# An LSTM recurrence over 512 steps with AdaLN and expert stages between the steps: zeros ahead of narrow input products, wide products and filling in every step

## The chip, the cores and the metric

One Trainium2 chip, 8 cores, one program on all of them. The time is device microseconds of the slowest core, from one launch; a number of runs gives a median. TensorE's clock has two levels, 1.2 and 2.4 GHz; the profile shows the granted share of the full one as PEclk (0.50 is 1.2 GHz, 1.00 is 2.4). The engines are PE (TensorE's matmuls), PEld (its weight loads), DVE (VectorE), ACT (ScalarE), POOL (GpSimd) and SP (SyncE, which issues DMAs).

## The reference

Four layers over x of shape (4, 512, 256), each added to x, each a conditioned mixer and a feed-forward part. The second layer's mixer is an LSTM whose state feeds the rest, and it sets the order of the kernel.

```python
x = x + _L0_ffn_ref(_L0_cond_ref(x, cond, ...))   # AdaLN with low-rank factors; 8 experts, top 2
x = x + _L1_ffn_ref(_L1_cond_ref(x, cond, ...))   # LSTM; 2 shared and 8 routed experts, top 2
x = x + _L2_ffn_ref(_L2_cond_ref(x, cond, ...))   # tanh mixer; 8 dense experts, top 2
x = x + _L3_ffn_ref(_L3_cond_ref(x, cond, ...))   # low-rank mixer; shared and selected experts
...
def _L1_cond_ref(x, h0, Wx, Wh, b):
    ...
    x_proj = jnp.einsum('ntd,df->ntf', x, Wx) + b
    def step(carry, xp_t):
        prev_h, prev_c = carry
        h_bar = xp_t + prev_h @ Wh
        i = jax.nn.sigmoid(h_bar[:, 0:Hdim])
        f = jax.nn.sigmoid(h_bar[:, Hdim:2 * Hdim])
        o = jax.nn.sigmoid(h_bar[:, 2 * Hdim:3 * Hdim])
        g = jnp.tanh(h_bar[:, 3 * Hdim:4 * Hdim])
        next_c = f * prev_c + i * g
        next_h = o * jnp.tanh(next_c)
        return ((next_h, next_c), next_h)
    ...
    _, hs = jax.lax.scan(step, (h0, c0), xs)
```

The state h has Hdim = 256 values, and a step has 1024 gates.

## The kernel before, in words

Two cores share a batch row. Each runs the whole recurrence of its row, 512 steps, and owns half of the tokens for everything behind it: 115, 78 and 63 tokens in three chunks, with a window of steps for each, (0, 230), (230, 386) and (386, 512). The first part (four tiles of 128 tokens: the first layer and the inputs of the gates, which go to the SBUF tile XP) runs before and within the opening, steps 0 to 229. While the steps of the second window run, chunk 0 does its experts and the later layers; chunk 1 does so over the third; chunk 2 follows the last step, with no step left beside it.

Work between the steps is cut into slots by a plan made ahead of time (`opening_plan`, `chunk_plan`): each engine's program walks through the same list, and at every slot calls `step(t)` and then the slot's pieces of other work. The opening has 227 slots and three bare steps behind them. It holds the tiles 1 to 3, 144 "set" pieces (weights split into a high and a low half in fp16: DVE's line L1026 does one piece), 64 "row" pieces (`factor_column`, L1542: fp32 products with one column that need a new weight block each), and a few "mat", "late" and "misc" pieces.

A step on TensorE: the inputs of the gates are put into three PSUM banks, LGA, LGB and LGO, by a product with the identity IDH (L1603, start=True; each waits on l_gate until ScalarE has read the bank of the step before). XP is laid out by (gate, half, t), so the 6, 6 and 4 columns of a step lie 1024 bytes apart in SBUF. Then come 16 products of the low weights (`low`, L1582: they wait for l_hi, the high half of h) and 16 of the high ones (`high`, L1592: they wait for l_lo, the low half). 12 of each are for LGA and LGB, the last ones for LGO. DVE sums the halves of each bank (L1039), ScalarE takes the tanh (TG, L792; TOG, L794), DVE makes the cell (L1044), ScalarE its tanh (TC, L797), and DVE the new h (H, L1052, one instruction for each of 2 chunks), its full value (L1053) and its low half (L1055).

From step 230 on (`t >= WINDOWS[0][1]`), a product is made wide: its result goes to 16 copies, 16 columns apart, in the bank (`wide`), with the last product of a bank kept narrow; the identity writes 16 copies of the inputs as well (96, 96 and 64 columns). Nobody reads the copies. And in the slots from step 230 on, `idle` adds matmuls with no use (L1623, 384 columns at most each) after the slot's other work. `streamed` adds up the columns of the slot's work, and `idle_columns` fills up to FILL columns or FILL_TIME, fp32 columns counted four times. The fill writes LGA with start=True, so it waits until ScalarE has read that bank.

Of the kernel before, what the change touches and what calls it, by code (L numbers as in the profile page):

```python
# [6 lines left out]
F16 = mybir.dt.float16  # L7
# [9 lines left out]
P = 128  # L17
# [321 lines left out]

COPIES = 16
FILL, FILL_TIME = 1024, 1120

def streamed(part, items):
# [31 lines left out]
def adaln_lstm_moe(nc, a, out, split):  # L377
    with ExitStack() as ctx:
        def sb(name, shape, dt=F32):
            return ctx.enter_context(nc.sbuf_tensor(name, shape, dt))  # L380
# [59 lines left out]
        HC, HID = sb("HC", [P, 2 * C]), sb("HID", [P, 2 * C])  # L440
        LB0, HBT = sb("LB0", [P, GC]), sb("HBT", [P, C])

        XP = sb("XP", [P, T * GC * 2], F16)
        HT = [sb(f"HT{i}", [P, C * WINDOWS[0][1]]) for i in range(2)]
        H16 = [sb(f"H16{i}", [P, C * 2], F16) for i in range(2)]
# [251 lines left out]
        def _(g):  # L697
            G.memset(IDF[:, :], 0.0).then_inc(s_gen, 1)
            G.memset(IDH[:, :], 0.0).then_inc(s_gen, 1)
            G.memset(PW[:, :], -0.5).then_inc(s_gen, 1)  # L700
            G.iota(IOTA[:, :], [[1, E]], base=0, channel_multiplier=0, allow_small_or_imprecise_dtypes=True).then_inc(s_gen, 1)
            g.wait_ge(s_gen, 4)
            G.affine_select(out=IDF[:, :], in_=IDF[:, :], compare_op=ALU.not_equal, fill=1.0, base=0,
                            pattern=[[-1, P]], channel_multiplier=1).then_inc(s_gen, 1)
            G.affine_select(out=IDH[:, :], in_=IDH[:, :], compare_op=ALU.not_equal, fill=1.0, base=0,
# [237 lines left out]
        def _(dve):  # L943
# [25 lines left out]
            V.tensor_scalar(LNX[:, :], LNX[:, :], SM[0:1, 0:1], SM[0:1, 2:3], ALU.subtract, ALU.mult)  # L969
            done(s_ln)  # L970

            dve.wait_ge(s_gen, 6)
            V.tensor_scalar(IDS[:, :], IDH[:, :], S, None, ALU.mult)

            dve.wait_ge(s_h, 2 * C)
# [533 lines left out]
        def _(pe):  # L1509
# [6 lines left out]
                        i += 1  # L1516
                return ins

            pe.wait_ge(s_gen, 6)
            pe.wait_ge(s_ln, 2)  # L1520
            for c in range(C):
                ins = PE.transpose(LGA[:, c:c + 1], LNX[0:1, c * P:(c + 1) * P], IDF[0:1, 0:1])
# [36 lines left out]
            def step(t):  # L1559
                n = t + 1  # L1560
                h = H16[t % 2]
                if t % P == 0 or t == AHEAD:

                    pe.wait_ge(d_free, d_at(*((("tile", 1), "xq") if t == AHEAD else (("tile", t // P), "xp")), GC - 1) + 1)

                def wh(w, c, pos):
                    m = GATE_AT[pos]
                    o = OFF["Wh_ifo"] + c * 768 + m * P if m < 6 else OFF["Wh_g"] + c * 256 + (m - 6) * P
                    return w[:, o:o + P]

                def wide(bank, k, c, w, copies):

                    dst = bank[:, :].rearrange("p (j w) -> p j w", w=16)[:, 0:copies, 2 * k:2 * k + w]
                    return dst, h[:, 2 * c:2 * c + w].unsqueeze(1).to_broadcast([P, copies, w])

                def low(bank, at, m, c):
                    for k in range(m):
                        if t >= WINDOWS[0][1]:
                            dst, src = wide(bank, k, c, 1, COPIES)
                        else:  # L1580
                            dst, src = bank[:, 2 * k:2 * k + 1], h[:, 2 * c:2 * c + 1]
                        ins = PE.matmul(dst, wh(WL, c, at + k), src, start=False, stop=False)  # L1582
                    return ins

                def high(bank, at, m, c):
                    for k in range(m):
                        last = c == C - 1 and k == m - 1
                        if t >= WINDOWS[0][1] and not last:
                            dst, src = wide(bank, k, c, 2, COPIES)
                        else:  # L1590
                            dst, src = bank[:, 2 * k:2 * k + 2], h[:, 2 * c:2 * c + 2]
                        ins = PE.matmul(dst, wh(WH, c, at + k), src, start=False, stop=last)  # L1592
                    return ins

                for (bank, at, m), read in zip(GATES3, l_gate):
                    if t:
                        pe.wait_ge(read, t)
                    inputs = XP[:, :].rearrange("p (q t) -> p q t", t=T)[:, 2 * at:2 * (at + m), t]
                    dst = bank[:, 0:2 * m]
                    if t >= WINDOWS[0][1]:  # L1600
                        dst = bank[:, 0:16 * COPIES].rearrange("p (j w) -> p j w", w=16)[:, :, 0:2 * m]
                        inputs = inputs.unsqueeze(1).to_broadcast([P, COPIES, 2 * m])
                    PE.matmul(dst, IDH[:, :], inputs, start=True, stop=False)  # L1603

                for c in range(C):
                    pe.wait_ge(l_hi[c], n)
                    for gates in GATES3[0:2]:
                        low(*gates, c)
                pe.wait_ge(l_lo, n)
                for gates, ready in zip(GATES3[0:2], l_pre):  # L1610
                    high(*gates, 0)
                    high(*gates, 1).then_inc(ready, 1)
                for c in range(C):
                    low(*GATES3[2], c)
                high(*GATES3[2], 0)
                high(*GATES3[2], 1).then_inc(l_pre[2], 1)

# [368 lines left out]
            for tile, others in OPENING:  # L1986
# [3 lines left out]
                for kind, k in others:  # L1990
# [12 lines left out]
                    elif kind == "mat" and k % 4 == 1:  # L2003
                        factor_rows(k // 4)
                    elif kind == "mat" and k % 4 == 2:
                        matrix(k // 4)
            for q in range(NQ):
                slot.until(WINDOWS[q][1])
                chunk(q, slot if q < NQ - 1 else none)
# [123 lines left out]
```

## Time and profile before

| | |
|---|---|
| runs | 1146.46, 1147.48, 1152.43 us, median 1147.48 |
| the profiled execution | 1150.81 us, span on its slowest core (core 5) 1148.9 us |
| spans of the 8 cores | 1136.4 to 1148.9 us, median of a die 1142.3 and 1142.9 us |
| mean granted clock | 0.738 (core 5) to 0.758 |
| busy on core 5 | PE 92%, PEld 79%, DVE 77%, ACT 51%, POOL 2% of the span |
| opening, 58.9 to 500.6 us | granted clock 0.50 |

The table's last row is a stretch of core 5, the core that all rows below come from where none is named. PE's 92% is a sum of pipelined matmuls, and says that TensorE is hardly ever empty, not that it is the bound. A step is read from timelines: a row is a start, a length, an engine, a line and an operation, out<-in; xN joins N instructions of one form into one row, whose length runs from the first's start to the last's end. In a square bracket stands the idle time before the row, and who ended it.

### The profile page before, as it was taken

The numbers are of one execution on the slowest core, as the hardware profiler recorded it, in microseconds if no ns is written. First come the engines' busy times: TensorE is split into PE (matmuls) and PEld (weight loads), VectorE is DVE, ScalarE is ACT, GpSimd is POOL, SyncE is SP. The second block draws the span as 40 slices with busy tenths as digits, with TensorE's granted clock in tenths as the row PEclk, the third lists the DMA queues.
The fourth block names the chain that finished last, engine by engine and source line by source line (L and its number), as shares of the span: only waits on it lengthen the run. The fifth ranks groups of instructions, "written<-read, shape, count | busy, mean of one in ns | idle before, by whom it ended". The sixth has DMA issues, their size and how long they took to land.

```text
span 1148.9 us, 56663 instructions; the slowest of 8 cores (1136.4 to 1148.9 us)
## 1 busy us (share of the span) xinstructions
PE 1054.1 (92%) x22382; PEld 910.8 (79%) x22382; DVE 883.3 (77%) x6977; ACT 581.9 (51%) x3226; POOL 22.6 (2%) x41
## 2 busy tenths in 40 slices
PE   6599989999998999899999999999999999998886
PEld 2378887888888888778899998887899988776774
DVE  1688888888888888877788888777778888777355
ACT  1354555566455555644665664433466663334541
POOL 1001000000000210000000000000000000000000
PEclk9555555555555555567999999888699999897687
DMA  9402354544366554334645343202046655213810
GB/s 273 152 3 71 98 161 143 173 148 164 102 196 194 165 181 132 116 100 122 196 123 150 104 123 113 75 5 76 3 132 184 187 177 147 77 48 110 261 32 3
DMA packets 100855, 144.17 MB, mean 125 GB/s; under 512 B 7746, under 2 KB 72930, under 8 KB 100589
## 3 DMA queue, kind: packets, MB, share of 16 engines
q1 hardware_dynamic: 100109, 139.64, 39.8%
q8 instruction: 175, 2.87, 1.0%
q0 software_dynamic: 480, 0.92, 0.3%
q14 instruction: 91, 0.75, 0.2%
HBM read 114.58 MB, written 25.43 MB: 122 GB/s over the span
## 4 chain that ended last, share of the span: by engine, by line
PE 69%; DVE 11%; issue 10%; ACT 6%; DMA 1%; SPq 1%; DVEq 1%; POOL 0%; POOLq 0%
PE LGA L1582 8%; PE DP L1670 8%; PE LGA L1592 8%; PE LGB L1582 6%; PE LGB L1592 6%; PE LGO L1582 5%; PE AP L1542 5%; PE LGO L1592 4%; PE AP L1670 4%; PE LGA L1603 4%; PE LGB L1603 4%; DVE H L1052 3%; PE LGO L1603 3%; DVE LGO L1039 2%; ACT TOG L794 2%
## 5 line engine op out<-in xcount | busy, mean ns | idle before, releaser
L792 ACT ACTIVATE TG<-LGA 128x3 f32<-128x3 f32 x512 | 89.2, 174 | 437.9 <-DVE LGA L1039 433.1
L1582 PE MATMUL LGA<-H,WL 128*128 128x16 f16 (+1 forms) x3072 | 206.4, 175 | 18.6 <-DVE H L1052 4.4
L1582 PEld LDWEIGHTS LGA<-H,WL 128*128 128x128 f16 x3072 | 168.3, 102 | 67.7 <-DVE H L1052 45.5
L1052 DVE SCALAR_TENSOR_TENSOR H<-TOG,TC 128x1 f16<-128x1 f32 x1024 | 147.9, 164 | 77.4 <-ACT TC L797 34.9
L1582 PE MATMUL LGB<-H,WL 128*128 128x16 f16 (+1 forms) x3072 | 197.9, 173 | 0.0
L797 ACT ACTIVATE TC<-DC 128x1 f32<-128x1 f32 x1024 | 168.4, 202 | 5.0
L1592 PE MATMUL LGA<-H,WH 128*128 128x2 f16 (+1 forms) x3072 | 158.1, 173 | 1.2 <-DVE H L1055 0.9
L1582 PEld LDWEIGHTS LGB<-H,WL 128*128 128x128 f16 x3072 | 156.8, 100 | 0.0
L1603 PE MATMUL LGA<-XP,IDH 128*128 128x96 f16 (+1 forms) x512 | 136.2, 266 | 17.0 <-ACT TG L792 7.7
L1592 PE MATMUL LGB<-H,WH 128*128 128x2 f16 (+1 forms) x3072 | 150.4, 171 | 1.3 <-issue 1.3
L1044 DVE SCALAR_TENSOR_TENSOR WORK<-TG 128x2 f32<-128x2 f32 x1024 | 142.3, 158 | 5.3
L1603 PE MATMUL LGB<-XP,IDH 128*128 128x96 f16 (+1 forms) x512 | 137.6, 269 | 0.0
L1582 PE MATMUL LGO<-H,WL 128*128 128x16 f16 (+1 forms) x2048 | 128.9, 173 | 0.0
L1039 DVE TENSOR_REDUCE LGA<-LGA 128x3 f32<-128x6 f32 x512 | 86.8, 170 | 50.0 <-PE LGA L1592 38.2
L1592 PE MATMUL LGO<-H,WH 128*128 128x2 f16 (+1 forms) x2048 | 123.9, 170 | 1.2 <-issue 1.2
L1603 PE MATMUL LGO<-XP,IDH 128*128 128x64 f16 (+1 forms) x512 | 121.8, 238 | 1.7
L1592 PEld LDWEIGHTS LGA<-H,WH 128*128 128x128 f16 x3072 | 116.6, 101 | 3.5 <-DVE H L1055 1.4
L1592 PEld LDWEIGHTS LGB<-H,WH 128*128 128x128 f16 x3072 | 117.5, 100 | 1.4 <-issue 1.4
L1039 DVE TENSOR_REDUCE LGO<-LGO 128x2 f32<-128x4 f32 x512 | 87.0, 170 | 17.7 <-PE LGO L1592 1.4
L1055 DVE TENSOR_TENSOR H<-HT,H 128x2 f16<-128x2 f32 x512 | 84.2, 164 | 17.9
L1603 PEld LDWEIGHTS LGA<-XP,IDH 128*128 128x128 f16 x512 | 67.7, 132 | 37.1 <-ACT TG L792 27.4
L794 ACT ACTIVATE TOG<-LGO 128x2 f32<-128x2 f32 x512 | 88.6, 173 | 16.1 <-DVE LGO L1039 1.4
(309 smaller groups left out, 2502.0 us busy)
## 6 DMA issues: line engine op xcount, KB each, us to landing
EW<-split_weights SPq DMA_DIRECT2D x244, 256.0 KB, 3.7
EW<-in_stream SPq DMA_DIRECT2D x48, 512.0 KB, 4.1
split_weights<-EW SPq DMA_DIRECT2D x48, 512.0 KB, 5.4
EW<-in_factors SPq DMA_DIRECT2D x32, 256.0 KB, 4.6
EW<-in_factors SPq DMA_DIRECT2D x8, 512.0 KB, 12.7
EW<-in_resident SPq DMA_DIRECT2D x7, 512.0 KB, 14.2
XP<-split_weights SPq DMA_DIRECT2D x8, 256.0 KB, 6.1
EW<-in_tmpw SPq DMA_DIRECT2D x6, 256.0 KB, 7.9
```

The lines of the kernel that those rows point to most:

```text
L792: A_.activation(TG[:, 4 * c:4 * c + 3], (LGA, LGB)[c][:, 8:11], ACT.Tanh, scale=1.0 / 128).then_inc(l_gate[c], 1)
L794: A_.activation(TOG[:, :], LGO[:, 8:10], ACT.Tanh, scale=1.0 / 128).then_inc(l_gate[2], 1)
L797: A_.activation(TC[:, c:c + 1], DC[:, c:c + 1], ACT.Tanh, scale=0.5).then_inc(l_tanh[c], 1)
L1039: V.tensor_reduce(bank[:, 8:8 + m], bank[:, 0:2 * m].rearrange("p (m v) -> p m v", v=2), AX.X, ALU.add).then_inc(summed, 1)
L1044: V.scalar_tensor_tensor(WORK[:, 2 * c:2 * c + 2], TG[:, 4 * c:4 * c + 2], 1.0, TG[:, 4 * c + 2:4 * c + 4], ALU.add, ALU.mult, accum_out=D ...
L1052: V.scalar_tensor_tensor(h16[:, c, 0:1], TOG[:, c:c + 1], 1.0, TC[:, c:c + 1], ALU.add, ALU.mult).then_inc(l_hi[c], 1)
L1055: V.tensor_tensor(h16[:, :, 1], hv, h16[:, :, 0], ALU.subtract).then_inc(l_lo, 1)
L1542: ins = PE.matmul(AP_[1][:, b * R + rr:b * R + rr + 1], src[:, b * P:(b + 1) * P], HID[:, C + c:C + c + 1], start=row_ == 0 and b == 0, st ...
L1582: ins = PE.matmul(dst, wh(WL, c, at + k), src, start=False, stop=False)
L1592: ins = PE.matmul(dst, wh(WH, c, at + k), src, start=False, stop=last)
L1603: PE.matmul(dst, IDH[:, :], inputs, start=True, stop=False)
L1670: return PE.matmul(dst, l_, r_, start=start and j == 0, stop=stop and j == 3 * len(terms) - 1)
```

## The change

Three things. The products (but the last of each bank) and the identity are wide in all 512 steps. The identity is now two instructions a bank: the first writes zeros over the 96, 96 or 64 columns, from a new SBUF tile ZERO that lies in one piece (96 columns, cleared by POOL at the start), with start=True; the second adds the step's 6, 6 or 4 inputs in place, start=False. That is 1536 matmuls more. And `idle` is called in the opening's 227 slots too, with FILL and FILL_TIME lowered from 1024 and 1120 to 960 and 864. Fill matmuls go from 109 to 585. In the opening, 88 slots get 864 columns, 61 (all with a row piece) 832, 25 get 288, 15 others 96 to 800, and 38 none.

```diff
--- before.py
+++ after.py
@@ -339,7 +339,7 @@
 
 
 COPIES = 16
-FILL, FILL_TIME = 1024, 1120
+FILL, FILL_TIME = 960, 864
 
 
 def streamed(part, items):
@@ -440,6 +440,7 @@
         HC, HID = sb("HC", [P, 2 * C]), sb("HID", [P, 2 * C])
         LB0, HBT = sb("LB0", [P, GC]), sb("HBT", [P, C])
 
+        ZERO = sb("ZERO", [P, 6 * COPIES], F16)
         XP = sb("XP", [P, T * GC * 2], F16)
         HT = [sb(f"HT{i}", [P, C * WINDOWS[0][1]]) for i in range(2)]
         H16 = [sb(f"H16{i}", [P, C * 2], F16) for i in range(2)]
@@ -698,8 +699,9 @@
             G.memset(IDF[:, :], 0.0).then_inc(s_gen, 1)
             G.memset(IDH[:, :], 0.0).then_inc(s_gen, 1)
             G.memset(PW[:, :], -0.5).then_inc(s_gen, 1)
+            G.memset(ZERO[:, :], 0.0).then_inc(s_gen, 1)
             G.iota(IOTA[:, :], [[1, E]], base=0, channel_multiplier=0, allow_small_or_imprecise_dtypes=True).then_inc(s_gen, 1)
-            g.wait_ge(s_gen, 4)
+            g.wait_ge(s_gen, 5)
             G.affine_select(out=IDF[:, :], in_=IDF[:, :], compare_op=ALU.not_equal, fill=1.0, base=0,
                             pattern=[[-1, P]], channel_multiplier=1).then_inc(s_gen, 1)
             G.affine_select(out=IDH[:, :], in_=IDH[:, :], compare_op=ALU.not_equal, fill=1.0, base=0,
@@ -969,7 +971,7 @@
             V.tensor_scalar(LNX[:, :], LNX[:, :], SM[0:1, 0:1], SM[0:1, 2:3], ALU.subtract, ALU.mult)
             done(s_ln)
 
-            dve.wait_ge(s_gen, 6)
+            dve.wait_ge(s_gen, 7)
             V.tensor_scalar(IDS[:, :], IDH[:, :], S, None, ALU.mult)
 
             dve.wait_ge(s_h, 2 * C)
@@ -1516,7 +1518,7 @@
                         i += 1
                 return ins
 
-            pe.wait_ge(s_gen, 6)
+            pe.wait_ge(s_gen, 7)
             pe.wait_ge(s_ln, 2)
             for c in range(C):
                 ins = PE.transpose(LGA[:, c:c + 1], LNX[0:1, c * P:(c + 1) * P], IDF[0:1, 0:1])
@@ -1575,7 +1577,7 @@
 
                 def low(bank, at, m, c):
                     for k in range(m):
-                        if t >= WINDOWS[0][1]:
+                        if True:
                             dst, src = wide(bank, k, c, 1, COPIES)
                         else:
                             dst, src = bank[:, 2 * k:2 * k + 1], h[:, 2 * c:2 * c + 1]
@@ -1585,7 +1587,7 @@
                 def high(bank, at, m, c):
                     for k in range(m):
                         last = c == C - 1 and k == m - 1
-                        if t >= WINDOWS[0][1] and not last:
+                        if True and not last:
                             dst, src = wide(bank, k, c, 2, COPIES)
                         else:
                             dst, src = bank[:, 2 * k:2 * k + 2], h[:, 2 * c:2 * c + 2]
@@ -1596,11 +1598,10 @@
                     if t:
                         pe.wait_ge(read, t)
                     inputs = XP[:, :].rearrange("p (q t) -> p q t", t=T)[:, 2 * at:2 * (at + m), t]
-                    dst = bank[:, 0:2 * m]
-                    if t >= WINDOWS[0][1]:
+                    if True:
                         dst = bank[:, 0:16 * COPIES].rearrange("p (j w) -> p j w", w=16)[:, :, 0:2 * m]
-                        inputs = inputs.unsqueeze(1).to_broadcast([P, COPIES, 2 * m])
-                    PE.matmul(dst, IDH[:, :], inputs, start=True, stop=False)
+                        PE.matmul(dst, IDH[:, :], ZERO[:, 0:2 * m * COPIES].rearrange("p (j w) -> p j w", j=COPIES), start=True, stop=False)
+                    PE.matmul(bank[:, 0:2 * m], IDH[:, :], inputs, start=not (True), stop=False)
 
                 for c in range(C):
                     pe.wait_ge(l_hi[c], n)
@@ -2004,6 +2005,9 @@
                         factor_rows(k // 4)
                     elif kind == "mat" and k % 4 == 2:
                         matrix(k // 4)
+                half, full = streamed(("tile", tile[0]), PLAN["tile", tile[0]][tile[1]]) if tile else (0, 0)
+                full += sum({"row": 4 * 4, "mat": 4 * 512, "misc": 64}.get(kind, 0) for kind, _ in others)
+                idle(slot.t - 1, idle_columns(half, full))
             for q in range(NQ):
                 slot.until(WINDOWS[q][1])
                 chunk(q, slot if q < NQ - 1 else none)
```

Lines of the changed kernel are 1 or 2 higher: the zeros are L1603, the narrow inputs L1604, the low products L1584, the high ones L1594, the fill L1624, the row L1544.

TensorE's order in a row slot of the opening, before (AP is the bank of the row products, HID their column, EW their weights):

```order
L1592 MATMUL LGO<-H,WH 128x2 x4
L1542 MATMUL AP<-HID,EW 128x1 x2
L1603 MATMUL LGA<-XP,IDH 128x6 [waits l_gatea]
L1603 MATMUL LGB<-XP,IDH 128x6 [waits l_gateb]
L1603 MATMUL LGO<-XP,IDH 128x4 [waits l_gateo]
L1582 MATMUL LGA<-H,WL 128x1 [waits l_hia]
```

and of the change:

```order
L1594 MATMUL LGO<-H,WH 128x2
L1544 MATMUL AP<-HID,EW 128x1 x2
L1624 MATMUL LGA<-WH,IDH 128x384 [waits l_gatea]
L1624 MATMUL LGA<-WH,IDH 128x384
L1624 MATMUL LGA<-WH,IDH 128x64
L1603 MATMUL LGA<-ZERO,IDH 128x16x6 [waits l_gatea]
L1604 MATMUL LGA<-XP,IDH 128x6
L1603 MATMUL LGB<-ZERO,IDH 128x16x6 [waits l_gateb]
L1604 MATMUL LGB<-XP,IDH 128x6
L1603 MATMUL LGO<-ZERO,IDH 128x16x4 [waits l_gateo]
L1604 MATMUL LGO<-XP,IDH 128x4
L1584 MATMUL LGA<-H,WL 128x16 [waits l_hia]
```

Between the row products and the next step's low products now stand a fill of 832 columns and six identities instead of three.

TensorE's order in an empty slot of chunk 0, ahead of step 332, before (128x16x6 is 16 copies of 6 columns):

```order
L1592 MATMUL LGO<-H,WH 128x2
L1623 MATMUL LGA<-WH,IDH 128x384 [waits l_gatea]
L1623 MATMUL LGA<-WH,IDH 128x384
L1623 MATMUL LGA<-WH,IDH 128x256
L1603 MATMUL LGA<-XP,IDH 128x16x6 [waits l_gatea]
L1603 MATMUL LGB<-XP,IDH 128x16x6 [waits l_gateb]
L1603 MATMUL LGO<-XP,IDH 128x16x4 [waits l_gateo]
```

and of the change:

```order
L1594 MATMUL LGO<-H,WH 128x2
L1624 MATMUL LGA<-WH,IDH 128x384 [waits l_gatea]
L1624 MATMUL LGA<-WH,IDH 128x384
L1624 MATMUL LGA<-WH,IDH 128x96
L1603 MATMUL LGA<-ZERO,IDH 128x16x6 [waits l_gatea]
L1604 MATMUL LGA<-XP,IDH 128x6
L1603 MATMUL LGB<-ZERO,IDH 128x16x6 [waits l_gateb]
L1604 MATMUL LGB<-XP,IDH 128x6
L1603 MATMUL LGO<-ZERO,IDH 128x16x4 [waits l_gateo]
L1604 MATMUL LGO<-XP,IDH 128x4
```

The fill is 160 columns shorter, and the wide inputs have become zeros followed by narrow inputs.

## Rows read from the trace of the kernel before

**Rows 1.** The page, section 2: tenths of full clock in 40 slices of the span.

```profile
PEclk9555555555555555567999999888699999897687
```

**Rows 2.** Windows, DVE's H line L1052 alone: start:end, length, busy (count), PEclk, DMA share, GB/s.

```profile
58.90:500.60 441.70, 64.22 (x458) 0.50 0.44 136
...
541.20:695.00 153.80, 25.13 (x167) 1.00 0.47 138
```

**Rows 3.** Timelines of DVE, PEld and PE, opening, one step: start, length, instruction.

```profile
302.38 0.17 DVE L1039 TENSOR_REDUCE LGA<-LGA 128x3 f32<-128x6 f32 x1
...
303.26 0.29 DVE L1052 SCALAR_TENSOR_TENSOR H<-TOG,TC 128x1 f16<-128x1 f32 x2
...
302.55 0.93 PEld L1542 LDWEIGHTS AP<-HID,EW 128*128 128x128 f32 x4
...
303.43 0.17 PE L1603 MATMUL LGA<-XP,IDH 128*128 128x6 f16 x1
...
303.51 0.22 PE L1582 MATMUL LGA<-H,WL 128*128 128x1 f16 x3
...
303.88 0.32 PE L1592 MATMUL LGA<-H,WH 128*128 128x2 f16 x6
```

**Rows 4.** Timeline of PE, expert stage, one step at 2.4 GHz.

```profile
621.86 0.30 PE L1592 MATMUL LGA<-H,WH 128*128 128x32 f16 x6
```

**Rows 5.** Timelines of DVE and PE, opening, a plain step.

```profile
79.96 0.26 DVE L1052 SCALAR_TENSOR_TENSOR H<-TOG,TC 128x1 f16<-128x1 f32 x2 [0.19 <-ACT TC L797]
...
80.18 0.24 PE L1582 MATMUL LGA<-H,WL 128*128 128x1 f16 x3 [0.31 <-DVE H L1052]
```

**Rows 6.** Waits of DVE, opening, then 500.6 to 1052.8: us, times, longest.

```profile
DVE LGA L1039 <- PE LGA L1592: 5.5, 15, 1.0
...
DVE LGA L1039 <- PE LGA L1592: 31.9, 87, 0.9
```

**Rows 7.** Timelines of PE and DVE, two filled steps of chunk 1.

```profile
1024.68 0.61 PE L1623 MATMUL LGA<-WH,IDH 128*128 128x384 f16 x3 [0.54 <-ACT TG L792]
1025.12 0.33 PE L1603 MATMUL LGA<-XP,IDH 128*128 128x96 f16 x1
...
1025.55 0.26 PE L1582 MATMUL LGA<-H,WL 128*128 128x16 f16 x3
...
1026.66 1.04 PE L1623 MATMUL LGA<-WH,IDH 128*128 128x384 f16 x3
1027.49 0.35 PE L1603 MATMUL LGA<-XP,IDH 128*128 128x96 f16 x1
...
1027.94 0.26 PE L1582 MATMUL LGA<-H,WL 128*128 128x16 f16 x3
...
1025.10 0.26 DVE L1052 SCALAR_TENSOR_TENSOR H<-TOG,TC 128x1 f16<-128x1 f32 x2 [0.19 <-ACT TC L797]
...
1027.11 0.29 DVE L1052 SCALAR_TENSOR_TENSOR H<-TOG,TC 128x1 f16<-128x1 f32 x2
```

**Rows 8.** Windows, DVE's weight-splitting line L1026 alone, opening.

```profile
58.90:500.60 441.70, 81.69 (x144) 0.50 0.44 136
```

**Rows 9.** Windows, the row line L1542 alone, opening: PE, then PEld.

```profile
58.90:500.60 441.70, 63.23 (x256) 59.59 (x256) 0.50 0.44 136
```

**Rows 10.** Timeline of PEld on core 0: fp32 weight loads at 2.4 GHz.

```profile
530.89 0.52 PEld L1826 LDWEIGHTS DP<-GTT,RB 10*128 10x128 f32 x4
```

**Rows 11.** Windows, fill line L1623 alone, where the opening passes into chunk 0.

```profile
505.20:509.80 4.60, 2.07 (x6) 0.57 (x6) 0.50 0.35 105
509.80:514.00 4.20, 0.21 (x1) 0.10 (x1) 0.98 0.44 129
```

**Rows 12.** Windows, all engines (PE, PEld, DVE, ACT, POOL), behind the opening.

```profile
500.60:1052.80 552.20, 541.16 (x12364) 470.66 (x12363) 441.08 (x3723) 280.36 (x1695) 3.99 (x6) 0.92 0.37 110
808.90:838.70 29.80, 29.45 (x611) 25.94 (x611) 21.70 (x188) 14.77 (x89) 1.26 (x2) 0.63 0.07 20
```

**Rows 13.** Waits of the whole span.

```profile
PE LGA L1522 <- DVEq L945: 6.2, 1, 6.2
```

## The prediction

> **What bounds the kernel now.** I went from the slices of the span to stage windows, then to the steps inside a stage, then to the waits. The slices [rows 1] show TensorE's granted clock at half speed (1.2 GHz of its 2.4) over the first 16 of 40, almost up to the end of the opening at 500 us, and mostly at full speed behind it. So it looks as if more than a third of the time were there for a faster clock to win. The windows of the H instruction, two to a step, say otherwise [rows 2]: the opening's 229 steps take 441.7 / 229 = 1.93 us each at 1.2 GHz, and the expert stage's 83.5 steps take 153.8 / 83.5 = 1.84 us at 2.4 GHz, with far more tile work. The recurrence hardly feels the clock.
>
> Why, shows one step [rows 3], with a factor row and a weight-splitting piece in it. H starts at 303.26, the low products at 303.51, the high ones at 303.88. They wait for VectorE's l_lo, about 0.6 after H, not for TensorE. Six products take 0.32 there, and 0.30 at 2.4 GHz with 32 columns each [rows 4]. So the step is a ring of VectorE and ScalarE round a TensorE that issues its products no faster at the higher clock. In a plain step the first low product starts 0.22 after H (79.96 to 80.18 [rows 5]). TensorE enters only where it comes later, and then with some 0.07 to spare: the low products (12 at about 26 ns, 0.31) must be through by 0.6. How often it enters, tells VectorE's wait for the high products [rows 6]: 5.5 us in 15 steps of the whole opening, but 31.9 us in 87 steps behind it. What the change can win in the opening by a faster TensorE is thus small; more lies behind it.
>
> **The terms.** The sum is against the profiled execution, 1150.8 us; the median of the three runs, 1147.5, is 0.3% below it.
>
> *Wide products in the opening.* Six high products take 0.30 with 32 columns at 2.4 GHz [rows 4] and 0.32 with 2 columns at 1.2 [rows 3]; three low ones with 16 columns take 0.26 at either clock (1025.55 and 1027.94 [rows 7]). Price 0.
>
> *Zeros and narrow inputs.* Wide identities of inputs take 0.43 together at 2.4 GHz (1025.12 to 1025.55) and 0.45 at 1.2 (1027.49 to 1027.94) [rows 7]. That the clock changes nothing says that they wait for their source, which lies strided in SBUF, rather than stream. The zeros lie side by side. The fills, whose source does so too, stream three matmuls of 1024 columns in 0.44 at 2.4 (1024.68 to 1025.12) and in 0.83 at 1.2 (1026.66 to 1027.49): 0.43 and 0.81 ns a column. 256 zero columns by that are 0.11 and 0.21, and the three narrow identities 0.08 (303.43 to 303.51 [rows 3]): I take 0.20 and 0.30 for all six. From above the wide products bound the strided write: 32 columns fit in 26 ns, so 256 in 0.21, and 0.30 for the six at 2.4 GHz. The far end, zeros as slow as inputs (0.51), is a rival below. The Trainium skill (PSUM — Partial Sum Buffer, Specifications (TRN2)) says that any non-contiguous access pattern slows matmuls significantly, and the zeros still write 16 strided pieces; by it alone the far end would hold, while the row of the wide products speaks against it.
>
> *Opening, a filled step at 2.4 GHz.* The fill waits for ScalarE's first tanh of the step, and began 0.45 before H (1026.66 against 1027.11 [rows 7]). 864 columns take 0.37, the identities 0.20: done 0.12 after H, inside the 0.22. Hidden. That cover is the wait for H itself; at 1.2 GHz it is gone: 0.70 + 0.30 − 0.45 = 0.55 after H, 0.33 late, 0.26 with the spare taken off.
>
> *Late steps of the opening at the higher clock.* The 5.5 us of 15 steps [rows 6] come from tile work and fp32 matmuls, whose streaming halves. I take −4 (0 to −5.5).
>
> *Plain steps.* A step with a piece (0.57, 144 of them [rows 8]) waits for VectorE at any clock. The other 85 may gain the 0.02 by which a high product's end comes earlier: −1.5 (0 to −7, if all 229 gain 0.03).
>
> *Row steps.* 64 steps hold four fp32 weight loads (256 in all, 59.6 us [rows 9]), 0.93 at 1.2 GHz (302.55 [rows 3]); with only 10 rows of contraction, on another core, four took 0.52 at 2.4 [rows 10]. They start 0.17 behind the reduce (302.38 to 302.55), H 0.88 behind it. Now 0.17 + 0.52 + 832 columns 0.36 + 0.20 − 0.88 = 0.37 after H: 0.15 late, of which spare and the piece on VectorE hide most. I take 0.03 × 64 = +2 (0 to +6).
>
> *Cold spells in the opening.* 38 of the 227 slots and the 3 bare steps get no fill, in some 25 groups; they hold fp32 work or short stages; I expect the clock to fall in some and to come back within a step or two of filled work. So it did where the plan passes from opening to windows: wide steps with fills ran at 0.50 from 505.2 and at 0.98 from 509.8 [rows 11]. 25 cold filled steps × 0.26 = +6. From below 0 (never falls), from above the rival of a clock that stays down.
>
> *Steps at 1.2 GHz behind the opening.* Their time follows from the mean granted clock [rows 12]: (1 − 0.92) × 2 × 552.2 = 88 us, some 36 steps of 2.4 us (the filled one at 1027.11 is 0.83 − 0.22 late [rows 7]). Each identity set is 0.15 shorter, each full fill by 160 columns, 0.13: −0.28 × 36 = −10 at most. Less fill can let the clock fall where it held, and not every step is bound by TensorE: I take −6 (−10 to −2).
>
> *Late steps there at 2.4 GHz.* The filled step at 1025.10 has its first product at 1025.55, 0.45 after H [rows 7]; 0.23 off the identities brings it back to 0.22. Of the 87 waits [rows 6], the 1.2 GHz steps above taken out, I give this to 16: × 0.2 = −3 (−4 to −1).
>
> *At nothing:* POOL's memset of 96 columns and the raised counts of s_gen lie in the first 6.2 us, in which TensorE waits for VectorE's queue [rows 13]. The last chunk, after step 511, has neither step nor fill: 0. DMAs, VectorE and ScalarE issue what they issued. The idle's new wait on l_gate is one that the identity behind it had anyway; what now queues behind it is the identity alone.
>
> Sum: −4 − 1.5 + 2 + 6 − 6 − 3 = −6.5, so 1144.3 for this execution and **1141.0** for the median.
>
> **The rivals.**
> (a) *The ring eats it.* The two terms behind the opening come at their small ends, −2 and −1 instead of −6 and −3: the sum is −0.5, about 1147; with 40 cold filled steps in the opening instead of 25 it is +3.4, 1151. For it: 1.93 against 1.84 in [rows 2]. Chance 0.26.
> (b) *Slower: the clock falls and stays down in the row stretches.* A cold row step has 0.17 + 0.93 + 832 × 0.81 ns = 0.68, + 0.30 − 0.88 = 1.20 after H, 0.9 late; mixed two to one with plain ones, 0.48 a step. The sum without cold spells is −12.5, so 26 such steps decide. 60 of them are +29, together +16: about 1164. For it: stretches behind the opening that have fills and wide products fall as low as 0.63 [rows 12]. Against: [rows 11]. Chance 0.13.
> (c) *Zeros as slow as inputs.* 0.31 more a step: a filled plain step at 2.4 GHz gets its first product 0.43 after H, 0.15 late with the spare off, 88 plain ones × 0.15 = 13; row steps 64 × 0.31 = 20; and the gains behind the opening mostly go, +6: with the sum of −6.5 that is +32.5, about 1180. Against: [rows 4]. Chance 0.05.
> (d) *The change doesn't do what it says, the opening stays at 1.2 GHz.* 88 plain steps × 0.26 + 64 × 0.9 = 81 in place of the +6, and the −4 is gone: +72.5, about 1220. Against: [rows 11]. Chance 0.02.
> (e) *Hardly a cold step.* The opening's +6 goes, its late steps give the full −5.5, the later ones −10 and −3: −5.5 − 1.5 + 2 − 10 − 3 = −18, about 1129. Chance 0.18. The forecast keeps 0.36.
>
> **The numbers.** A measurement of this kernel can tell about 0.5%, 5.7 us, from no change; the forecast lies just beyond, at −6.5. Faster: all of (e) and 0.26 of the forecast's 0.36, 0.44. Within: the other 0.10 and (a), 0.36. Slower: (b), (c), (d), 0.20. The range runs from just under (e), 1127, where plain steps gain a little more, to just over (b), 1165, and leaves out (c), (d) and the tails. The forecast's own, with its terms at mixed ends, is 1135 to 1146.
>
> **What would show it.** Right: the opening's granted clock near 0.9 instead of 0.50, with its steps still at 1.91 to 1.95 us; the wait of the reduce for the products down from 31.9 to about 22 behind the opening; the six identities in 0.20 to 0.30; no more than some 25 opening steps at 1.2 GHz with a fill. Wrong: a zero identity of 0.15 a bank (c), long stretches of rows at 0.50 with steps of 2.5 us (b), or an opening of 1.87 us a step, which would say that the clock gives the ring more than the expert stage shows.

## The result and the profile after

The changed kernel takes 1160.24 us (median of 20 runs), the kernel before 1151.45 in its 20: ratio **1.0059**, 95% interval 1.0038 to 1.0079. (Two of the changed kernel's 20 executions, at 1170 us, were in a slower state with a lower clock, and the ratio leaves them out.) By the ratio it is slower by some 7 us where 6.5 less were forecast. The profiled execution took 1163.42 us; its slowest core (core 4) has a span of 1161.2, the other cores 1139.6 to 1160.8.

The page of the changed kernel, the row that answers to [rows 1], and the queue that brings instructions (packets, MB, share of the DMA engines; 175 packets and 2.87 MB before):

```profile
PEclk9689899899899787888999999897889999987887
...
q8 instruction: 191, 3.13, 1.1%
```

The clock did what the change is made for: the opening stands at 8 and 9 tenths where it stood at 5. The windows of H on core 4, opening and behind, as in [rows 2]:

```profile
58.20:517.50 459.30, 62.55 (x458) 0.89 0.44 132
517.50:1066.50 549.00, 82.40 (x564) 0.93 0.37 111
```

229 steps in 459.3 us are 2.01 us each, at 0.89 of the clock; before, they took 1.93 at 0.50. VectorE's waits for the high products in the two stretches, as in [rows 6]:

```profile
DVE LGA L1041 <- PE LGA L1594: 24.7, 41, 1.9
...
DVE LGA L1041 <- PE LGA L1594: 31.1, 78, 2.8
```

24.7 us instead of 5.5 in the opening, and 31.1, as much as before, behind it. What TensorE was late for is in its own waits, opening only. "issue" stands for a wait that nothing in the profile explains:

```profile
PE LGA L1584 <- issue: 3.3, 3, 1.7
PE LGB L1584 <- issue: 3.1, 5, 1.2
...
PE LGB L1604 <- issue: 1.9, 1, 1.9
PE LGA L1594 <- issue: 1.8, 2, 1.2
PE LGO L1594 <- issue: 1.0, 1, 1.0
...
PE LGO L1603 <- issue: 0.2, 1, 0.2
```

They sum to 11.3 us. The kernel before had, in its opening on core 5:

```profile
PE LGB L1592 <- issue: 1.3, 1, 1.3
...
PE LGA L1582 <- issue: 0.4, 1, 0.4
```

To see it over all cores I sorted each core's steps by their rows in the timelines. A step is "waiting" if TensorE waited in it for over 0.15 us with releaser "issue"; else it is at 1.2 or 2.4 GHz by the granted clock at its first low product. The length of those steps minus that of the same steps before, in us, mean of 8 cores of one execution each (number of steps in brackets):

```
                 waiting      1.2 GHz, row   1.2 GHz, other   2.4 GHz        sum
opening         +6.7 (8.9)    +4.6 (6.9)     +3.8 (23.9)      -7.5 (189.4)  +7.7
behind it       +5.4 (9.1)     -             -1.8 (34.5)      -4.7 (238.4)  -1.0
```

The last chunk adds 0.8 (93.4 to 94.2): 7.5 us, against some 7 measured. Without the first column the change would be 4.6 us faster. That column is net of the waits that the kernel before had too; the waits themselves rise by 11.2 us a core, from 3.7 to 14.9. Compared core by core, with nothing taken off, the waiting steps come to +14.8 and those at 2.4 GHz to −8.3 and −6.8: the sums of the two rows stay, the parts are good to some 2 us.

One such wait, core 4, TensorE, start and length:

```profile
371.20 0.51 PE L1624 MATMUL LGA<-WH,IDH 128*128 128x384 f16 x3
371.55 0.20 PE L1603 MATMUL LGA<-ZERO,IDH 128*128 128x96 f16 x1
371.59 0.17 PE L1604 MATMUL LGA<-XP,IDH 128*128 128x6 f16 x1
...
371.75 0.23 PE L1584 MATMUL LGA<-H,WL 128*128 128x16 f16 x3
...
371.90 0.20 PE L1584 MATMUL LGA<-H,WL 128*128 128x16 f16 x2
373.85 0.19 PE L1584 MATMUL LGA<-H,WL 128*128 128x16 f16 x1 [1.74 <-issue]
```

The row step, the like of [rows 3], goes as the prediction has it: fill, six identities in 0.20 (371.55 to 371.75), then the low products. Eight of them are out; the ninth comes at 373.85, after 1.74 us with no releaser. SyncE issued three transfers 6 us earlier (weights in 512 KB, a row block 256 KB, split weights out 512 KB):

```profile
364.88 0.34 SPq L595 DMA_DIRECT2D EW<-in_stream  x1
365.27 0.43 SPq L603 DMA_DIRECT2D EW<-in_factors  x1
365.74 0.52 SPq L612 DMA_DIRECT2D split_weights<-EW  x1
```

and the DMA queues show, first for 367.0 to 371.4, then for 371.4 to 371.5 (packets, MB, share of the 16 engines):

```profile
q1 hardware_dynamic: 535, 1.24, 88.2%
...
q8 instruction: 1, 0.02, 55.3%
```

Up to 371.4 the kernel's own packets hold 88% of the DMA engines. Then comes one packet of the instruction queue, and 2.4 us after its start TensorE goes on.
The wait has an after-effect: the granted clock ahead of it, within it, and behind (start:end, length, busy time of PE, PEld, DVE, ACT and POOL, PEclk, DMA share, GB/s):

```profile
364.00:371.40 7.40, 6.86 (x169) 6.06 (x166) 6.45 (x51) 3.87 (x23) 0.00 (x0) 1.00 0.77 218
371.40:373.80 2.40, 0.71 (x17) 0.54 (x15) 1.04 (x6) 0.62 (x3) 0.00 (x0) 1.00 0.22 32
376.00:389.00 13.00, 11.94 (x233) 10.25 (x230) 9.16 (x69) 5.86 (x31) 0.00 (x0) 0.50 0.43 141
```

TensorE stands idle for 1.7 us, up to 373.85, and from 376 on 13 us run at 1.2 GHz, with fills. Of the 106 spells at 1.2 GHz in the opening of the 8 cores, 42 begin right behind such a wait (30 of 75 us a core). A row step in this spell, H first, then TensorE:

```profile
382.04 0.29 DVE L1054 SCALAR_TENSOR_TENSOR H<-TOG,TC 128x1 f16<-128x1 f32 x2
...
381.36 0.99 PE L1544 MATMUL AP<-HID,EW 128*128 128x1 f32 x4
382.21 0.85 PE L1624 MATMUL LGA<-WH,IDH 128*128 128x384 f16 x3
382.87 0.27 PE L1603 MATMUL LGA<-ZERO,IDH 128*128 128x96 f16 x1
...
383.19 0.24 PE L1584 MATMUL LGA<-H,WL 128*128 128x16 f16 x3
```

Rows, fill and identities (0.32, 382.87 to 383.19) end 1.15 after H at 382.04; the prediction had 1.20.

### The profile page after: what moved, and what is told of

It reads as the page before. It is cut to its first block, busy times and chain, and to the rows that moved or that the text cites. A ratio compares the mean times of both kernels' runs of the same rounds, so it can differ in the third digit from the quotient of the medians.

```text
span 1161.2 us, 60688 instructions; the slowest of 8 cores (1139.6 to 1161.2 us)
## 1 busy us (share of the span) xinstructions
PE 1040.8 (90%) x24394; PEld 910.1 (78%) x24394; DVE 879.8 (76%) x6977; ACT 575.1 (50%) x3226; POOL 22.2 (2%) x42
## 3 DMA queue, kind: packets, MB, share of 16 engines
q8 instruction: 191, 3.13, 1.1%
## 4 chain that ended last, share of the span: by engine, by line
PE 57%; DVE 18%; issue 13%; ACT 9%; DMA 1%; SPq 1%; DVEq 1%; POOL 0%; POOLq 0%
PE LGA L1584 10%; PE LGA L1594 7%; PE LGA L1624 6%; PE LGB L1584 6%; PE LGB L1594 5%; DVE H L1054 5%; PE DP L1671 4%; PE LGO L1584 4%; DVE LGO L1041 3%; PE LGO L1594 3%; ACT TOG L796 3%; ACT TC L799 3%; PE AP L1544 2%; PE AP L1671 2%; ACT TG L794 2%
## 5 line engine op out<-in xcount | busy, mean ns | idle before, releaser
L1584 PE MATMUL LGA<-H,WL 128*128 128x16 f16 x3072 | 206.5, 181 | 30.5 <-DVE H L1054 10.3
L1584 PE MATMUL LGB<-H,WL 128*128 128x16 f16 x3072 | 202.2, 179 | 4.0 <-issue 4.0
L1584 PEld LDWEIGHTS LGA<-H,WL 128*128 128x128 f16 x3072 | 153.0, 98 | 59.2 <-DVE H L1054 37.5
L1584 PEld LDWEIGHTS LGB<-H,WL 128*128 128x128 f16 x3072 | 154.0, 97 | 5.1 <-issue 5.1
L1594 PE MATMUL LGA<-H,WH 128*128 128x32 f16 (+1 forms) x3072 | 154.3, 177 | 2.2 <-issue 1.8
L1594 PE MATMUL LGB<-H,WH 128*128 128x32 f16 (+1 forms) x3072 | 148.4, 175 | 0.3 <-issue 0.3
L1624 PE MATMUL LGA<-WH,IDH 128*128 128x384 f16 (+7 forms) x585 | 125.0, 313 | 20.7 <-ACT TG L794 15.4
L1584 PE MATMUL LGO<-H,WL 128*128 128x16 f16 x2048 | 131.8, 179 | 0.6 <-issue 0.6
L1594 PE MATMUL LGO<-H,WH 128*128 128x32 f16 (+1 forms) x2048 | 122.8, 174 | 1.0 <-issue 1.0
L1594 PEld LDWEIGHTS LGA<-H,WH 128*128 128x128 f16 x3072 | 112.3, 97 | 10.0 <-issue 2.5
L1594 PEld LDWEIGHTS LGB<-H,WH 128*128 128x128 f16 x3072 | 114.3, 97 | 0.4 <-issue 0.4
L1603 PE MATMUL LGA<-ZERO,IDH 128*128 128x96 f16 x512 | 111.5, 218 | 3.0 <-ACT TG L794 1.4
L1603 PE MATMUL LGB<-ZERO,IDH 128*128 128x96 f16 x512 | 107.1, 209 | 0.3 <-ACT TG L794 0.3
L1603 PE MATMUL LGO<-ZERO,IDH 128*128 128x64 f16 x512 | 100.3, 196 | 0.2 <-issue 0.2
```

Of the source, the lines that this page charges most:

```text
L1603: PE.matmul(dst, IDH[:, :], ZERO[:, 0:2 * m * COPIES].rearrange("p (j w) -> p j w", j=COPIES), start=True, stop=False)
L1624: PE.matmul(LGA[:, 0:w], IDH[:, :], WH[:, OFF["Wh_ifo"]:OFF["Wh_ifo"] + w], start=True, stop=True)
```

## The experiments

Two theories. **F**: the change adds 2012 products (1536 identities, 476 fills), 16 blocks of instructions, and TensorE waits for them. **C**: the filled steps at 1.2 GHz alone make it slower. Each ratio is to the kernel before, with its 95% interval. For all of them, mean of 8 cores: the opening and the steps behind it in us, and TensorE's waits for instructions in either.

```
run                        ratio   opening  behind   waits: opening, behind
before                     1        440.9   550.2    1.8   1.9
the change                 1.0059   448.6   549.2    6.8   8.1
e1 more products           1.0145   445.5   565.3    4.4   5.2
e2 no fill in the opening  1.0067   450.2   549.9    2.0   7.5
e3 no fill in row slots    1.0089   454.9   546.2    5.4   4.6
e4 opening as before       0.9973   440.4   547.3    1.1   5.4
e5 short products          1.0066   447.6   552.8    8.0   3.7
e6 change, loads paced     1.0184   469.1   545.4    0.2   4.7
e7 before, loads paced     1.0266   473.2   551.6    0.0   2.4
e8 e4, loads paced         1.0141   459.0   549.8    0.0   8.2
e9 e4, zeros after fills   0.9932   439.0   548.0    0.4   4.0
e10 e9, store later        0.9917   438.4   547.8    0.1   4.4
e11 change, store later    0.9963   439.4   548.7    0.9   6.0
e12 e11, zeros after fills 0.9981   440.7   546.3    0.7   2.6
```

**e1, more products.** Against the kernel before:

```diff
...
-                        inputs = inputs.unsqueeze(1).to_broadcast([P, COPIES, 2 * m])
-                    PE.matmul(dst, IDH[:, :], inputs, start=True, stop=False)
+                        PE.matmul(dst, IDH[:, :], inputs.unsqueeze(1).to_broadcast([P, COPIES, 2 * m]), start=True, stop=False)
+                        PE.matmul(bank[:, 0:2 * m], IDH[:, :], ZERO[:, 0:2 * m], start=False, stop=False)
+                    else:
+                        PE.matmul(bank[:, 0:2 * m], IDH[:, :], ZERO[:, 0:2 * m], start=True, stop=False)
+                        PE.matmul(bank[:, 0:2 * m], IDH[:, :], inputs, start=False, stop=False)
```

> The kernel before, with three narrow products with the identity added to each step (6, 6 and 4 zero columns, in the opening ahead of the inputs, later behind the wide inputs): 1536 products more, no wide products in the opening, no fill there. Nothing is left out of the result. Theory F (TensorE waits for its own instructions: its waits for nothing that the profile shows rose from 3.9 to 15.1 us a core between 58 and 1053 us, and each ends some 2.4 us after a packet of the instruction queue began): these waits rise to about 10 us and the time by 5 to 9 us, ratio 1.004 to 1.008, with the opening's clock still at 0.50. Theory C (only the filled steps at 1.2 GHz cost): three products of 0.03 us, most of them behind the wait for H: 0 to +2 us, ratio 1.000 to 1.002.

Measured 1.0145 (1.0118 to 1.0171), more than either. The waits rose as F says, from 3.7 to 9.6. But 15 of the 21 us lie behind the opening, where the median time from H to the high products went from 0.627 to 0.671: the three products stand behind wide inputs, and the high products come 0.04 later. The run mixes two costs and decides little.

**e2, no fill in the opening.** Against the change:

```diff
-                idle(slot.t - 1, idle_columns(half, full))
```

> The changed kernel without the fill in the opening (zeros, wide products and narrow inputs in all 512 steps stay). Theory C: the opening's some 30 cold steps cost nothing more since no fill stands in them, -9 us against the change, ratio to the kernel before 0.997 to 1.000; the opening's granted clock falls well below 0.9. Theory F: 428 to 490 of the 2012 added products go, so the waits for instructions fall only from 15 to about 12 us: -3 us, ratio 1.003 to 1.005. Both together: 0.995.

1.0067 (1.0043 to 1.0091): a miss for both theories. The waits in the opening are back at 2.0, although 687 identities more than before stand there (F had 12 us for the whole run, and 9.5 came), but the clock is down too: 200 of its 229 steps run at 1.2 GHz, and there zeros and wide products are not free. Those steps with rows are 0.13 longer than before (+7.2 us), the others 0.02 (+3.4).

**e3, no fill in row slots.** Against the change:

```diff
-                idle(slot.t - 1, idle_columns(half, full))
+                if not any(kind == "row" for kind, _ in others):
+                    idle(slot.t - 1, idle_columns(half, full))
```

> The changed kernel without the fill in the opening's slots that hold a row piece (62 slots, some 180 fill products less). Theory C: the cold row steps (7.5 a core at 2.61 us instead of 1.90) give back 5 us, if the clock does not fall for lack of that fill: ratio 1.001. Theory F: 180 products fewer of 2012, -1 us: ratio 1.005.

1.0089 (1.0065 to 1.0114), slower than both expected. A row step at 1.2 GHz now takes some 2.0 us instead of 2.6, as C has it, but 83 steps of the opening run at 1.2 GHz instead of 32, and those of them without rows cost some 11 us. Without the fill in the row slots the clock does not stay up in the slots between.

**e4, the opening as before.** Against the change:

```diff
-                        if True:
+                        if t >= WINDOWS[0][1]:
...
-                        if True and not last:
+                        if t >= WINDOWS[0][1] and not last:
...
-                    if True:
+                    if t >= WINDOWS[0][1]:
...
-                idle(slot.t - 1, idle_columns(half, full))
```

(with the narrow identity of the kernel before in the other branch)

> The opening exactly as in the kernel before (narrow products, no zeros, no fill); from step 230 on as in the change (zeros and narrow inputs, shorter fill). The prediction's terms behind the opening, -6 and -3: ratio 0.992. Theory F: 846 products more there, 6 of the 16 blocks, +4 us of waits for instructions behind the opening, which leave -1 to 0: ratio 0.998 to 1.001. Ring theory (the late first product was within the spare of the wait for l_lo, so the shorter identity gains little): 0.997 to 1.000 without added waits.

0.9973 (0.9948 to 0.9998). Behind the opening the steps at 1.2 GHz give 2.0 and those at 2.4 GHz 5.8, 7.8 together where −9 was forecast; the waits for instructions take 4.9 of it back. The time lies just below F's 0.998 to 1.001, and within the ring theory's 0.997 to 1.000; but that theory has no added waits, and the waits behind the opening rose by 3.5 us, near F's 4.

**e5, short products.** Against the kernel before, at the end of each slot of the opening:

```diff
+                half, full = streamed(("tile", tile[0]), PLAN["tile", tile[0]][tile[1]]) if tile else (0, 0)
+                if not half and not full and not any(kind in ("row", "mat", "misc") for kind, _ in others):
+                    idle(slot.t - 1, [1] * 14)
```

> The kernel before with 14 products of one column (the identity with one weight column into LGA, with no use, after the wait on l_gate) in each of the opening's 88 slots with nothing but a weight-splitting piece: 1232 products more, all in the 0.45 us between the first tanh and H in which TensorE waits anyway (14 at 26 ns and the identities are 0.45), clock as before. 
1.0066 (1.0035 to 1.0096). The waits of the slowest core in the opening, and the opening's window:

```profile
PE LGO L1584 <- issue: 1.7, 2, 0.9
...
PE LGO L1594 <- issue: 1.2, 2, 0.7
PE LGA L1594 <- issue: 1.0, 2, 0.8
PE LGB L1594 <- issue: 0.8, 1, 0.8
...
PE LGA L1625 <- issue: 0.5, 1, 0.5
...
57.60:502.10 444.50, 415.98 (x9874) 381.01 (x9871) 373.10 (x3017) 247.39 (x1353) 13.01 (x18) 0.50 0.43 136
```

The clock stays at 0.50 and the median step of the opening is 1.862 us instead of 1.859, so the products themselves are hidden. Yet on the mean of the cores the opening is 6.7 us longer, and its waits go from 1.8 to 8.0. Compared step by step from H to H, the steps of the opening in which neither kernel waits so are as long as before (−0.3 us for all of them together): the whole loss lies in the waiting ones. C can't make that: instructions alone cost as much here as the whole change.

**e6 to e8, loads paced.** The change, the kernel before and e4, each with this on SyncE:

```diff
+                    r, use = ring(what, i)
+                    sp.wait_ge(raw_in[r], 16 * (use + 1))
-                        load_row(rows.pop(0))
+                        h = rows.pop(0)
+                        load_row(h)
+                        sp.wait_ge(half_in[h % 2], 16 * (h // 2 + 1))
```

> The changed kernel; in the opening SyncE waits until a weight load has landed before it issues the row load, and for that before it issues the store (before, all three, 1.3 MB, are issued within 1.3 us of each other). Theory F: the instruction packet finds a shorter queue, the opening's waits for instructions fall from 6.8 to 2 or 3, the time by 4 to 5 us, ratio 1.001 to 1.003, unless the later loads come too late for the pieces. Theory C: no change, ratio 1.006.

> The kernel before with the same waits on SyncE in the opening as in the paced run of the change. Theory F: only the 1.8 us of waits for instructions in its opening can go: ratio 0.998 to 1.000. If it is faster by more, pacing does something else than help the instruction packets; if slower, loads come too late.

> The opening as in the kernel before with the waits on SyncE, from step 230 on as in the change. The two effects added, 0.997 and the 1.1 us of waits that the opening had in that run: ratio 0.996 to 0.997.

1.0184 (1.0134 to 1.0234), 1.0266 (1.0209 to 1.0322) and 1.0141 (1.0095 to 1.0187): all three are slower than expected, while the waits for instructions in the opening fell as F says (0.2, 0.0 and 0.0 us). In the opening of e6, slowest core, TensorE waited:

```profile
PE AP L1548 <- DMA EW<-in_factors: 22.9, 8, 5.8
...
PE LGA L1588 <- issue: 0.4, 1, 0.4
```

With shorter bursts hardly a wait for instructions is left, with the same instructions. But the row load, held back until the weight load has landed, now comes late itself: TensorE waited 22.9 us for it, and 42.7 on e7's slowest core. That eats the gain.

**e9, e10, zeros only after fills; the store later.** e9 against e4 (the other steps behind the opening keep wide inputs in one product a bank, 87 steps have zeros), and e10's edit, on SyncE, which leaves the row load where it was:

```diff
-                    if t >= WINDOWS[0][1]:
+                    if t >= WINDOWS[0][1] and not slow[0]:
+                        dst = bank[:, 0:16 * COPIES].rearrange("p (j w) -> p j w", w=16)[:, :, 0:2 * m]
+                        PE.matmul(dst, IDH[:, :], inputs.unsqueeze(1).to_broadcast([P, COPIES, 2 * m]), start=True, stop=False)
+                    elif t >= WINDOWS[0][1]:
...
+                        slow[0] = full > 0 or bool(idle_columns(half, full))
```

```diff
                     if i >= RS:
+                        r, use = ring(what, i)
+                        sp.wait_ge(raw_in[r], 16 * (use + 1))
                         store(i - RS)
```

> The opening as in the kernel before; from step 230 on the shorter fill, and zeros with narrow inputs only in the 87 steps that follow a slot with a fill or with fp32 work; the other steps keep the wide inputs in one product a bank. Theory F: some 260 products more and the fill's shorter pieces fewer, so the waits for instructions behind the opening stay at 2 to 3 us, and the gain of 5 to 6 us (the late steps) stays: ratio 0.994 to 0.996. Ring theory: the gain sits in those 87 steps, the others lose nothing by the wide inputs. If the gain is in the other steps: 0.999 to 1.000.

> As the run with zeros only after fills, and in the opening SyncE waits until the weight load has landed before it issues the store (the row load goes out at once, as before). Theory F: the opening's 1.8 us of waits for instructions fall to about 1; the rows are not late, since their load is not held up: ratio 0.993 to 0.995. Rival: the wait on SyncE holds the next load back, the pieces come late: slower than 1.000.

0.9932 (0.9907 to 0.9956) and 0.9917 (0.9887 to 0.9946), both faster than the kernel before and the change; the intervals don't part them. For the later store alone that is the control: with the opening as it was before, it shortens the opening by 0.6 us (439.0 to 438.4). e9 keeps 5.3 of e4's 7.8 us with a third of the added products; its waits behind the opening, 4.0, are above the 2 to 3 expected.

**e11, e12, the change with fewer waits.** The change with e10's edit; e12 also with e9's rule behind the opening.

> The changed kernel, and in the opening SyncE waits until the weight load has landed before it issues the store. Theory F: the largest burst falls from 1.3 to 0.8 MB, the opening's waits for instructions from 6.8 to 2 to 4 us: 3 to 5 us shorter than the change, ratio 1.001 to 1.003. Theory C alone: 1.006.

> The changed kernel with both: in the opening everything as in the change but for SyncE's wait before the store, and behind it zeros only after a fill or fp32 work. If the waits for instructions are the term that the prediction lacked, what is left comes near its sum of -6.5: cold steps +8, the other steps of the opening -7.5, behind it -6, waits +3: ratio 0.996 to 0.999. If not, 1.003 or more.

0.9963 (0.9936 to 0.9989), below the 1.001 to 1.003 that F had, and 0.9981 (0.9953 to 1.0009), as expected, though its interval holds 1. One wait on SyncE, which takes no instruction from TensorE and no column from the fill, turns the change from slower to faster. Waits of e11's slowest core in the opening, and its window:

```profile
PE LGB L1586 <- issue: 0.9, 2, 0.5
PE LGA L1586 <- issue: 0.7, 1, 0.7
...
57.90:498.20 440.30, 412.13 (x9833) 360.82 (x9830) 369.88 (x3017) 243.00 (x1352) 12.74 (x18) 0.94 0.45 137
```

1.6 us on this core, where core 4 of the change had 11.3. The mean opening is 9.2 us shorter than in the change: 5.8 in waiting steps, and, with 24 steps at 1.2 GHz instead of 32, 2.1 in those: fewer waits stand ahead of a fall of the clock (5 of 69 spells start behind one). That second part I had not expected. The opening itself gains nothing by its clock: with the waits gone, it takes 439.4 us filled at 0.94 (e11) and 438.4 unfilled at 0.50 (e10), and the best runs are those that leave it as it was.

## Why the prediction was wrong, point by point

- *Wide products, 0.* Right at 2.4 GHz (median from H to the high products 0.58 in the opening, 0.606 before). At 1.2 GHz they and the zeros cost 0.02 to 0.13 a step (e2), which the price left out; few steps of the change run so.
- *Zeros and narrow inputs, 0.20 and 0.30.* Measured 0.20 and 0.32 in the steps shown. Rival (c) fell: at 2.4 GHz a zero identity of 96 columns, written in 16 strided pieces, gives way to the next instruction after 0.04 (371.55 to 371.59). The Trainium skill (PSUM — Partial Sum Buffer, Specifications (TRN2)) says that any non-contiguous access pattern slows matmuls significantly; that row does not agree.
- *Late, plain and row steps of the opening, −3.5 together.* Right in sign, too small: −7.5 in steps at 2.4 GHz.
- *Cold spells, +6.* +8.4, in 31 steps, 4.6 of it in 7 row steps, which the term had not priced apart. A cold row step is as late as rival (b) worked out (1.15 for 1.20 after H). Part of the spells begins behind the waits, a trigger that the prediction didn't have. The measured time lies near (b)'s 1164 by another cause: the clock did not stay down, and of its 60 cold steps these 31 came.
- *Behind the opening, −6 − 3.* −1.8 − 4.7 = −6.5, and −7.8 in e4. The gain lies at 2.4 GHz more than at 1.2, and most of it in the steps behind fills and fp32 work (e9).
- *The failed step: "At nothing … DMAs, VectorE and ScalarE issue what they issued".* It counted the 2012 new products by their time on TensorE and not as instructions that must be brought in. That term is +6.7 + 5.4 = **+12.1 us**. In the opening it is shown from both sides: adding hidden instructions makes it (e5), and taking the burst away from in front of the instruction packets removes it, with the instructions left (e11; e6 for the waits alone). Behind the opening the waits are of the same kind, at the same counts, but no run took the bursts away there. Fewer instructions went with fewer waits (5.4 us in e4, 4.0 in e9; 6.0 in e11, 2.6 in e12), within what executions of one code differ by: that half is argued.

Without that term, and without the last chunk's 0.8, the sum is −7.5 + 8.4 − 6.5 = −5.6, where −6.5 was forecast. That the two lie so close is luck: the parts miss by −4.0, +2.4 and +2.5, which cancel. e11 and e12, with most of the opening's waits gone, measure −4 and −2. The signs that the prediction gave also parted: the clock of about 0.9 came, the steps of 1.91 to 1.95 us and the wait of 22 us did not, and nothing in its list of signs looked at TensorE's unexplained waits, though the trace of before had some. One reading was off without any effect on the sum: the half speed in [rows 1] covers slices 2 to 17, not the first 16.

Not settled: what an added instruction costs. e1 and e2 have the same 687 identities more in the opening, and waits of 4.4 and 2.0 us. Nor how the waits behind the opening (8.1 us in the change, 2.6 to 8.2 in runs with the same or fewer instructions there) depend on the weight loads; SyncE's issues there were not moved. They also vary from one execution to the next: 8.1, 4.7 and 6.0 us in the change, e6 and e11, whose code behind the opening is the same. So the +5.4 is known to some 3 us.

## What to carry to other kernels

Count instructions as a load of their own: in a kernel of many short products, price each block of them that is added against the bursts of DMA that it must pass, and look for waits with releaser "issue" before adding more. Fill with few long products rather than many (by the count of instructions; not tried here), and put costly forms only where a step is late (e9). Where such waits show, spread the transfers: a wait between two large ones can gain more than it costs, if the transfer that somebody waits for goes first (e11 against e6).

## What the runs showed of the hardware

- Instructions came in packets of 16 KB, 256 of 64 bytes, over a queue of their own but through the same 16 DMA engines. In the opening of either kernel a packet seldom began before TensorE had passed into the block ahead of it (43 of 616 packets in the change); for the others it took 1.4 us from there to the packet's start in the median of the change's opening and up to 6.8, and a block of 256 lasted 5.6 us (6.4 before). In delays of under 1 us the kernel's own packets held 11% of the DMA engines, in those of over 2.5 us 79%. With 2.4 us from the packet's start to the first instruction, a delay of some 3 us is what a block of 5.6 can bear, as an estimate (5.6 − 2.4 = 3.2): 19% of the packets in the change's opening were later than 3.3, 2.4% in e11.
- The Trainium skill (Runtime: NRT & Kernel Launch, Instruction fetch mechanics) says that blocks of 16 KiB, 256 instructions, are fetched over a DMA queue of the engine's own while the block ahead is executed, and that this cost is mostly hidden. The size agrees with this case's packets. So does "mostly", by the count: TensorE waited for 18 of the 180 blocks that a core fetched in the steps of the change, and for 5 of 165 before. But these few cost 14.9 us a core.
- A wait of 1.7 us on TensorE at 2.4 GHz was followed by 13 us at 1.2 GHz (windows above), so a late packet can be paid twice where fills stand in the slots.
